# A transformer layer on one core: first-pass scores placed between the projection's tiles, with a shorter lead and a later shift

### What is the reference?

```python
x = x + attn(layernorm(x))      # rope on q and k, full softmax over 1024 keys, W_out, b_out
x = x + ffn(layernorm(x))       # base + shared low rank + top 2 of 6 routed low-rank paths

def attn(x):
    q, k, v = split(x @ W_attn)                       # 256 + 64 + 256 columns
    s = einsum('bkgqd,bkld->bkgql', rope(q), rope(k)) / 4
    ctx = einsum('bkgql,bkle->bkgqe', softmax(s), v)
    return ctx.reshape(B, L, 1024) @ W_out + b_out
```

### What does the change do?

Both stages stand in one block, so each engine goes from the last tile to the step loop without a barrier between; most of the diff's length is functions that move ahead unchanged. Units 0 to 11 of the first pass are issued behind tiles 19 to 30, in four banks that the first stage gives up: values and transposes have one bank each instead of two. The lead is 12 instead of 16. The transfers of the first keys and queries are issued during the first stage, and the first shift is made and stored there. In the step loop the logarithm is at step 3 of a block behind the step's other work, and GpSimd's difference, the split and the turn are at step 4 (before: steps 0, 1 and 2). For the sums of the projection's weights, VectorE first adds the two halves and TensorE has two products instead of four.

```diff
-LEAD = 16
+LEAD = 12
+EARLY = 12
-        bank_qk, bank_v, bank_pt, bank_sum = 0, 2, 4, 6
+        bank_qk, bank_v, bank_pt, bank_early = 0, 2, 3, 4
+        early_at = tuple(range(TILES - 1 - EARLY, TILES - 1))
-            at_shift, at_split, at_turn = 0, 1, 2
+            at_shift, at_turn = 3, 4
 ...
             def unit(j):
-                slot = j % 4 if j < LEAD - 4 else j % 2
-                return j // TPB, j % TPB // QUAD, j % QUAD, bank_s1 + 2 * slot
+                bank = bank_early + 2 * ((j + 1) // 2 % 2) if j < EARLY else bank_s1 + 2 * (j % 2)
+                return j // TPB, j % TPB // QUAD, j % QUAD, bank
 ...
 # TensorE
                 for t in range(TILES + 2):
-                    if t >= 2:
-                        turn(t - 2)
-                    if t < TILES:
-                        project(t)
+                    if t < TILES:
+                        project_rows(t)
+                    if t == TILES + 1:
+                        scores(0)
+                    if t >= 2:
+                        turn(t - 2)
+                    if t in early_at:
+                        scores_max(early_at.index(t))
-                for j in range(LEAD):
-                    scores_max(j)
-                scores(0)
                 for n in range(UNITS):
 ...
 # VectorE, first stage
                 for t in range(TILES + 2):
+                    if t - 1 in early_at:
+                        row_max(early_at.index(t - 1))
                     if t < TILES:
                         products(t)
 ...
+                    if t == TILES - 3:
+                        turn_shift(0)
 ...
 # ScalarE, first stage
+                    if t - 2 in early_at and summed(early_at.index(t - 2)):
+                        sum_exp(early_at.index(t - 2))
+                    if t - 2 == early_at[TPB - 2]:
+                        log_sum(0)
+                    if t == TILES - 4:
+                        high_shift(0)
 ...
 # ScalarE, step loop
                     probabilities(n)
-                    if kt == at_shift and pb + 1 < BLOCKS:
-                        log_sum(pb + 1)
-                    if kt == at_split and pb + 1 < BLOCKS:
+                    if kt == at_turn and pb + 1 < BLOCKS:
                         high_shift(pb + 1)
 ...
                     if n + LEAD - 1 < UNITS and summed(n + LEAD - 1):
                         sum_exp(n + LEAD - 1)
+                    if kt == at_shift and pb + 1 < BLOCKS:
+                        log_sum(pb + 1)
 ...
 # GpSimd, step loop
+                    if kt == at_turn and pb + 1 < BLOCKS:
+                        new_shift(pb + 1)
+                        low_shift(pb + 1)
                     if kt > 0:
                         add_keys(n)
-                    if kt == at_shift and pb + 1 < BLOCKS:
-                        new_shift(pb + 1)
-                    if kt == at_split and pb + 1 < BLOCKS:
-                        low_shift(pb + 1)
```

More of the change, by code:

```diff
@@ L212, in layer_kernel @@
         a_ones = sem("a_ones")
+        a_rows = sem("a_rows")
         a_sums = sem("a_sums")
@@ L747, in unit @@
             def unit(j):
-                slot = j % 4 if j < LEAD - 4 else j % 2
-                return j // TPB, j % TPB // QUAD, j % QUAD, bank_s1 + 2 * slot
+                bank = bank_early + 2 * ((j + 1) // 2 % 2) if j < EARLY else bank_s1 + 2 * (j % 2)
+                return j // TPB, j % TPB // QUAD, j % QUAD, bank
             def before(j):
-                return j - 4 if j < LEAD - 2 else j - 2
+                if j < EARLY:
+                    return j - 1 if j % 2 == 0 else j - 3
+                return j - 2 if j >= EARLY + 2 else -1
             def summed(j):
@@ L814, in put_shift, with load, load_dims, load_rows @@
                                 "o (q i c) -> o q i c", q=QUAD, c=SQUARE), rows[0:1, h, k]).then_inc(b_shift[pb % 2], 16)
-                fetch_kv(sp, 1)
-                fetch_q(sp, 2)
+                def load(dst, src):
+                    sp.dma_start(dst, src).then_inc(weights_in, 16)
+                def load_dims(e, lo, hi, done):
+                    sp.dma_start(x_raw[e % 3][:, :, lo:hi],
+                                 x_d[:, :, e * HT + lo:e * HT + hi]).then_inc(done, 16)
+                def load_rows(e):
+                    tiles = slice(pieces[e], pieces[e + 1])
+                    sp.dma_start(xs[:, tiles, :], x_t[:, tiles, :]).then_inc(x_in[e], 16)
@@ new lines, in _ @@
+                load_dims(0, 0, HT // 2, xd_first[0])
+                load_rows(0)
+                load_dims(0, HT // 2, HT, xd_first[1])
+                load_rows(1)
+                for e in (1, 2):
+                    load_dims(e, 0, HT, xd_in[e % 3])
+                    load_rows(e + 1)
+                for e in range(2):
+                    rows = slice(e * QUAD * P, (e + 1) * QUAD * P)
+                    sp.dma_start(wo[e], w_out[rows, :].rearrange("(q p) n -> p q n", p=P)).then_inc(wo_in, 16)
@@ new lines, in _ @@
+                load(bo_row[:, :], b_out.partition_broadcast(P))
+                load(br_row[:, :], b_router.partition_broadcast(P))
+                load(masks_sb[:, :], masks)
+                for c in range(DC):
+                    rows = slice(c * P, (c + 1) * P)
+                    load(wf[:, c, 0:D], w_base[rows, :])
+                    load(wf[:, c, D + R:D + NLR].rearrange("p (e r) -> p e r", r=R),
+                         a_r[:, rows, :].rearrange("e p r -> p e r"))
+                load(wf[:, :, D:D + R], a_s.rearrange("(c p) r -> p c r", p=P))
@@ new lines, in _ @@
+                load(wf[:, :, D + NLR:NF], w_router.rearrange("(c p) e -> p c e", p=P))
+                load(wlr[0:R, :], b_s)
+                load(wlr[R:NLR, :], b_r.rearrange("e r d -> (e r) d"))
+                load(wlr[NLR:NLR + 1, :], b_base.unsqueeze(0))
+                for hb in range(2 * B - 1):
+                    for e in ((3, 4) if hb == 0 else (hb + 4,)):
+                        if e < 2 * B:
+                            sp.wait_ge(a_xl, 2 * (e - 2))
+                            sp.sem_inc(apart, 1)
+                            load_dims(e, 0, HT, xd_in[e % 3])
+                            load_rows(e + 1)
+                    if hb == 2:
+                        for par in range(2):
+                            sp.wait_ge(a_stored[par], 16 * nstores)
+                        sp.wait_ge(consts, nconsts)
+                        sp.sem_inc(apart, 1)
+                        fetch_q(sp, 0)
+                    if hb == 2 * B - 2:
+                        put_shift(0)
+                    store(sp, hb // 2, hb % 2)
+                    if hb == 3:
+                        fetch_q(sp, 1)
+                        fetch_kv(sp, 1)
+                        fetch_q(sp, 2)
@@ L818, in _ @@
                 store(sp, B - 1, 1)
-                put_shift(0)
+                sp.wait_ge(a_proj, TILES)
+                sp.sem_inc(apart, 1)
                 fetch_q(sp, 3)
-                fetch_kv(sp, 2)
-                fetch_q(sp, 4)
                 for par in range(2):
@@ L834, in _ @@
                         put_shift(pb + 1)
+                    if pb == 0:
+                        fetch_kv(sp, 2)
+                        fetch_q(sp, 4)
                     if pb % 2 == 0 and pb > 0 and pb // 2 + KRING - 1 < BLOCKS // 2:
@@ L899, in low_context, with x_low @@
                                             ALU.subtract).then_inc(b_ctx_low, 1)
-                new_shift(0)
-                low_shift(0)
+                nc.gpsimd.memset(qkr[:, :, QK:PC * P], 0.0).then_inc(consts, 1)
+                def x_low(i):
+                    slot, cols = i // 2 % 2, slice(i % 2 * 2 * P, (i % 2 + 1) * 2 * P)
+                    pool.wait_ge(a_xh, i + 1)
+                    if i >= 4:
+                        pool.wait_ge(a_proj, 2 * (i - 4) + 2)
+                    nc.gpsimd.tensor_tensor(x_l[:, slot, :, cols], x_raw[i // 2 % 3][:, :, cols], x_h[slot][:, :, cols],
+                                            ALU.subtract).then_inc(a_xl, 1)
@@ new lines, in deviation, with rotate @@
+                def deviation(i):
+                    pool.wait_ge(a_var, i + 1)
+                    nc.gpsimd.tensor_tensor(pair_rstd[:, i % 4, :], pair_var[:, i % 4, :], neg_half[:, :],
+                                            ALU.pow).then_inc(a_rstd, 1)
+                def rotate(t):
+                    p = t % 2
+                    pool.wait_ge(a_rope, 3 * (t + 1))
+                    if t >= 2:
+                        pool.wait_ge(a_qkt, t - 1)
+                    by_dim = qkr[:, p, 0:QK].rearrange("p (b i h) -> p b h i", i=DK, h=HPG)
+                    c, s = (a[:, p, :].rearrange("p (b h i) -> p b h i", i=DK, h=HPG) for a in (rope_c, rope_s))
+                    nc.gpsimd.tensor_tensor(by_dim, c, s, ALU.add).then_inc(a_roped, 1)
@@ new lines, in _ @@
+                pool.wait_ge(a_rows, 1)
+                x_low(0)
+                pool.wait_ge(consts, nconsts - KRING)
```

(303 more changed lines are left out.)

682 lines of the change are left out of this document (167 added, 515 removed).

### What did one profiled run look like?

One profiled execution on the slowest core, in us unless ns is written; L12 is line 12 of the kernel. 1 busy time (PEld: TensorE's weight loads), 2 busy tenths in 40 slices (PEclk: granted clock), 3 DMA queues, 4 the chain that ended last, 5 costly groups with the idle time before them and its releaser, 6 DMA issues.

```text
span 1196.4 us, 19801 instructions
## 1 busy us (share of the span) xinstructions
PE 1148.6 (96%) x5960; PEld 503.8 (42%) x5960; DVE 845.3 (71%) x1192; ACT 992.0 (83%) x2106; POOL 820.8 (69%) x861
## 2 busy tenths in 40 slices
PE   6885989999999999999999999999999999999998
PEld 5872223333333333333333333333333333333687
DVE  5877666777777777777777777777777777774387
ACT  4554888899899988888998998888899989988564
POOL 6871897777777777677777777777777777778500
PEclk9995999999999999999999999999999999999999
DMA  8853111111111111111111111111111111100012
GB/s 274 266 174 107 32 34 37 42 42 42 42 43 39 40 36 37 35 38 42 43 42 41 42 42 42 36 35 42 42 41 42 42 42 40 42 5 2 1 63 80
DMA packets 58363, 66.20 MB, mean 55 GB/s; under 512 B 25249, under 2 KB 35730, under 8 KB 58258
## 3 DMA queue, kind: packets, MB, share of 16 engines
q1 hardware_dynamic: 57698, 64.15, 18.9%
q10 hardware_dynamic: 560, 0.79, 0.2%
HBM read 49.17 MB, written 15.73 MB: 54 GB/s over the span
## 4 chain that ended last, share of the span: by engine, by line
PE 83%; POOL 3%; ACT 3%; DVE 2%; issue 2%; POOLq 0%; ACTq 0%; DVEq 0%
PE ps L1035 39%; PE ps L1007 17%; PE ps L1022 10%; PE ps L1059 9%; PE ps L1050 3%; PE ps L957 2%; POOL key_sums L884 2%; ACT probs L1210 1%; DVE negm L1313 1%; ACT ps L1160 1%; POOL xs L919 1%; PE ps L981 1%; PE ps L730 1%; PE ps L972 0%; DVE values L1253 0%
## 5 line engine op out<-in xcount | busy, mean ns | idle before, releaser
L1313 DVE TENSOR_REDUCE negm<-ps 128x1 f32<-128x1024 f32 x512 | 625.3, 1223 | 277.8 <-PE ps L1007 274.6
L884 POOL TENSOR_TENSOR key_sums<-key_sums,probs 128x512 f32<-128x512 f32 x384 | 491.2, 1279 | 201.2 <-ACT probs L1210 191.0
L1210 ACT ACTIVATE probs<-ps 128x512 f32<-128x512 f32 x1024 | 559.0, 604 | 77.5 <-PE ps L1022 71.9
L1035 PE MATMUL ps<-probs,values 128*64 128x512 f32 x2048 | 551.7, 617 | 0.3 <-DVE ctx_even L1329 0.2
L1160 ACT ACTIVATE ps<-ps,negm 128x1024 f32<-128x1024 f32 x256 | 279.7, 1093 | 12.9 <-DVE negm L1313 12.9
L1007 PEld LDWEIGHTS ps<-k,q 48*128 48x128 f32 x1024 | 97.1, 187 | 429.9 <-issue 248.7
L1007 PE MATMUL ps<-k,q 48*128 48x512 f32 x1024 | 258.4, 505 | 20.3 <-ACT ps L1160 17.1
L1022 PE MATMUL ps<-q,k 50*128 50x512 f32 x1024 | 209.4, 405 | 2.4 <-ACT probs L1210 2.3
L1035 PEld LDWEIGHTS ps<-probs,values 128*64 128x64 f32 x2048 | 107.2, 135 | 158.2 <-ACT probs L1210 91.5
L1059 PE MATMUL ps<-wo_h,late 128*128 128x256 f32 x512 | 123.0, 305 | 1.0 <-DVE q L721 1.0
L881 POOL TENSOR_TENSOR key_sums<-probs 128x512 f32<-128x512 f32 x64 | 81.6, 1274 | 55.0 <-ACT probs L1210 55.0
(11 more groups left out here) (93 smaller groups left out, 932.3 us busy)
## 6 DMA issues: line engine op xcount, KB each, us to landing
q<-qk_parts SPq DMA_DIRECT2D x384, 64.0 KB, 2.5
qk_parts<-late SPq DMA_DIRECT2D x16, 512.0 KB, 3.5
k<-qk_parts SPq DMA_DIRECT2D x64, 128.0 KB
k<-qk_parts SPq DMA_DIRECT2D x64, 64.0 KB
q<-shift_rows SPq DMA_DIRECT2D x256, 2.0 KB
out_dram<-values SPq DMA_DIRECT2D x16, 256.0 KB, 2.1
xs<-in_L_attn_x_dram SPq DMA_DIRECT2D x7, 512.0 KB, 5.6
probs<-in_x_dims_dram SPq DMA_DIRECT2D x5, 512.0 KB, 4.4
```

Of the source, the lines that this page charges most:

```text
L884: nc.gpsimd.tensor_tensor(total, total, new, ALU.add).then_inc(b_sum, 1)
L1035: mm = nc.tensor.matmul(ps[h * DV:(h + 1) * DV, bank_ctx, :], values[:, rows, g * DV:(g + 1) * DV], probs[:, n % RING, h, :], start=(kt == ...
L1210: nc.scalar.activation(probs[:, n % RING, h, :], ps[:, bank_scores(n, h), :], ACT.Exp).then_inc(b_exp2, 1)
L1313: nc.vector.tensor_reduce(negm[:, pb % 4, j % TPB:j % TPB + 1], ps[:, bank:bank + 2, :], AX.XY, ALU.max, negate=True).then_inc(b_max, 1)
```

### How long did it take before?

| what | value |
|---|---|
| time, median of 3 | 1198.7 us (1198.63 to 1199.96) |
| time of the profiled execution | 1198.16 us |
| its span | 1196.4 us |
| TensorE matmul busy | 1148.6 us (96%) |
| VectorE busy | 845.3 us (71%) |
| ScalarE busy | 992.0 us (83%) |
| GpSimd busy | 820.8 us (69%) |

### What was predicted before the run?

TensorE was taken to bound the second stage, but not the wait between the stages. The terms: 1198.7 - 23.3 + 9.4 + 2 + 2 - 2 = 1186.8, rounded up to 1188 us; range 1181 to 1199 us.

### Faster or slower?

Slower: a run takes 3.5% more time than it did.

The changed kernel takes 1240.97 us (1238.12 to 1241.81) against 1198.66 us before, a ratio of 1.0349 with a 95% interval of 1.0332 to 1.0367. The forecast was 1188 us.

What follows compares the result with a forecast made beforehand.

Steps and rivals of the forecast that it cites:

- The shift's slack: Step loop: turn to landing takes about 5.5 us against some three steps of 1.97 us, so no loss was summed.
- The rival: Step loop: shift 0.4 us late in each of 63 blocks, TensorE stalls 25 us, about 1213 us; chance of slower 0.12.
- The wait between the stages: From the barrier at 89.94 us to the first score product at 113.26 us: 23.3 us to be saved.
- single banks and the start: One transpose bank and one value bank instead of two, and the start of the loop: 2 us lost.
- The longer tiles: First stage, tiles 19 to 30: VectorE limits them, each of twelve grows by 0.78 us, 9.4 us together.
- The gain in the first blocks: First four blocks: GpSimd's shift stands where the probabilities it needs next are already there, 2 us back.
- The four more steps with a first-pass unit: Step loop: lead of twelve instead of sixteen, four more steps at about 0.5 us of TensorE each, 2 us lost.

### Why was the prediction wrong?

The main cause is the place of the shift in the step loop: from step 4 of a block on, its chain of transfers ends later than TensorE's work up to the product that needs it (7.2 us against 6.8 in one block), so TensorE waits in nearly every block, 63 times in all. With only the shift moved to steps 3 and 4 (logarithm; difference, split and turn) in the old kernel the time rose from 1197 to 1262.8 us. With the shift put back two steps in the changed kernel, and the lead at 14, the time was 1183.0 us; with the same lead and the late shift it was 1250.7 us. Neither the single block nor the shorter lead costs the time by itself. But the lead of 12 is why the shift came late: a block's eighth unit then comes at step 3 of the block ahead, with 14 at step 1, and the shift needs all eight.

- **The shift's slack, the step that failed.** The prediction saw the danger. It set about 5.5 us from turn to landing against some three steps of 1.97 us, 5.9 us, and therefore left no loss in the sum. The 5.5 us was about right: 5.47 us in one block (610.03 to 615.50 us) and 5.71 in the next, though by other terms: the 1.4 us of the write hold its issue of 0.34 us already, and the last read took 1.75 us from the start of its issue. The slack was wrong. The 1.97 us was an average over all steps; two of the steps in question take 1.68 us each in the chain of waits. And the turn does not stand at the start of step 4: VectorE takes that step's row maximum first, so the turn starts at 610.03 us, 1.6 us after step 4's first-pass product (608.41). The parts it turns were complete at 609.6 us; a turn ahead of that row maximum was not tried. In the kernel before, TensorE's own work from that product to the next block's first score product takes 6.8 us (597.13 to 603.93), which leaves 5.2 us behind the turn and not 5.9. In the changed kernel the same stretch took 7.2 us in one block and 7.5 in the next.
- **The rival.** The prediction's way to slower, a wait of 0.4 us in each of 63 blocks for 25 us, had the right mechanism but less than half of the size: blocks grew by 0.91 us on average (15.69 to 16.60) and the loop by 59.4 us. The wait was 0.4 us in the first of the two blocks and 0.7 us in the second, and behind it the two score products took 0.50 us of the chain instead of 0.24, as they no longer overlap with the product ahead of them.
- **What the reads cost and what they do not.** With two of the four reads left out from block 5 on, 1.2 us of issue a block, the loop is 42.0 us shorter, and 17.4 of its 59.4 us are left. In that kernel TensorE waits 0.27 us at step 4 behind the logarithm, which delays ScalarE's exponentials; this is seen in the trace and was not tried by itself.
- **The wait between the stages.** The prediction read 23.3 us without a step of the loop, of which 9.4 us for longer tiles and 2 us for single banks and the start were to be lost again, 11.9 us net. The loop in fact starts 16.3 us earlier. The stretch from the last tile's rotation to the first exponential shrank by 21.9 us (85.87 to 112.2 us before, 91.47 to 95.9 after), near the 21.3 us that those terms give without the tiles. Tiles 18 to 31 together took 9.6 us longer (55.67 to 85.87 us before, 51.71 to 91.47 after), near the 9.4. What the sum left out is the tiles ahead of them: tile 18 is rotated 4.0 us earlier than before. No run shows which part of the change brings that.
- **The longer tiles.** Forecast was that VectorE limits them and each grows by 0.78 us. VectorE does limit them, 30.00 us busy in the 30 us from 62 us. But ten tiles pass between the row maxima at 62.10 and 90.42 us, 2.83 us each against 2.32 us, so 0.51 us. That the twelve still came near 9.4 us together is luck: from tile 18 to 19 alone, where a store landed late, 4.90 us passed.
- **The gain in the first blocks.** 2 us were expected back from the shift's new place on GpSimd. From the first exponential to the fifth block's context copy 85.1 us passed before. With the shift at steps 1 and 2 it was 82.4 us, 2.7 of the 2.9 us by which that whole loop is shorter: the gain is there, and it lies in the first blocks. With the late shift it was 90.6 us, a loss.
- **The four more steps with a first-pass unit, 2 us.** With a lead of 14 there are two more such steps, 1 us by the same price. The run with that lead and the early shift shows nothing of it: from the seventh block's context copy to the last exponential 890.9 us passed, 891.1 before.

The Trainium skill, DMA: Bandwidth & Descriptors, section "Rules for kernel authors", advises to issue a transfer early, compute, and wait for its semaphore late, so that the fixed setup cost overlaps with it. This case's trace agrees: in the kernel before, with the turn at step 2, one product in the whole execution waited for the shift, 0.3 us, and in the changed kernel, with the turn at step 4, 63 waited, 30.6 us together.

### What carries over to other kernels?

A chain of small transfers that hides behind compute has a deadline; before it is moved later, its length is to be counted in the trace from its first input to its last landing, and the slack in the steps that really stand between, not in average ones. In a loop of 64 blocks 0.9 us a block costs more than a start that is 16 us earlier gives. When two changes come together, time each with the other undone: here the early start, with the shift put back and the lead at 14, made the kernel 1.2% faster.

### What did the runs show of the hardware?

- One store of the first stage was slow while other transfers ran. In the changed kernel it was issued behind six reads of queries on the same queue, and it landed after 9.67 us; its neighbour ahead of these reads took 4.24 us. TensorE was busy 16.51 of the 20 us from 40 us, 18.02 before, with the DMA engines busy 92% of the time, 85% before. The kernel before has such a store too: the slowest landed after 7.2 us, and ScalarE waited 3.1 us for a store there, 2.8 us in the changed kernel. Which transfer slows the store was not tried.

```profile
36.23 4.24 DMA qk_parts<-late
40.55 0.34 SPq L274
...
45.27 9.67 DMA qk_parts<-late
```

The lines are of the chain of waits of the changed kernel; L274 fetches queries.

- A wait of 0.4 us on TensorE cost more than itself: behind such a wait a block's first two score products took 0.50 us of the chain of waits (615.63 to 616.14 us in one block), where they take 0.24 us in most other steps. There they start before the first-pass product ahead of them has ended (607.01 us, with that product running for 0.50 us from 606.66); behind the wait it had ended at 615.42 us.
- TensorE can be drawn as busy all the time and still be behind. With two of the four reads left out the profile has TensorE busy 100.00 of the 100 us from 600 us on, as before, but with 504 matmuls instead of 511.
